# A graph attention layer: the part in front of the first batch in another order

### What is the reference?

```python
feats   = jnp.einsum('bnf,hfo->bhno', h, kernel)
f_self  = jnp.einsum('bnf,hfd->hbnd', h, attention_kernel)
f_other = jnp.einsum('bnf,hfd->hbdn', h, attention_kernel_2)
scores  = jnp.einsum('hbnd,hbdm->hbnm', f_self, f_other)
masked  = a_h * scores
masked  = jnp.where(masked >= 0, masked, 0.2 * masked) / jnp.sqrt(16.)
masked  = masked + jnp.where(a_h == 0, -1e9, 0.)
attn    = jax.nn.softmax(masked, axis=-1) * jnp.where(a_h == 0, 0., 1.)
out     = relu(attn @ feats + bias)
x       = _layernorm(x + out, axis=-1)
```

### Which lines change?

Everything acts in front of the first batch, but for the rows of ones and zeros (3 x 6144 bfloat16), which are now written through a float32 view, `ONES` being the float32 whose bits are two bfloat16 ones. The weights and the bias are loaded on ACT's queue, and the first batch's parts and stacks go there as well. SP turns each mask of the first stage as soon as it is made, and loads the next stage's edges after all 12 stack copies have landed. PE runs 12 transposes of `ident` first; its rounds write to a bank of `z` each. ACT writes part 0 straight from PSUM and squares from PSUM; VectorE subtracts from PSUM. Pool writes the rows of the stacks before it makes masks; the second `other_st` row block is written in the first batch.

```diff
@@ block.sync
             load_x(0, 0)
-            (w_proj, w_val, bias_rep loads on sp)
             for j in range(SJ):
                 load_edges(0, 0, j)
-            for k in range(3):
-                stack(0, k, 0, 0)
             for j in range(SJ):
                 sp.wait_ge(mask_made, j + 1)
                 turn(0, 0, j)
+            sp.wait_ge(stacks_in, 16 * STACK_DMAS)
+            for j in range(SJ):
                 load_edges(0, 1, j)
@@ block.gpsimd (ident is made first, as before)
+            pool.memset(other_st[0][KR:KR + 3, :, :].bitcast(F32), ONES).then_inc(ones_rows, 1)
+            pool.wait_ge(ones_rows, 1)
+            pool.memset(self_st[0][KR:KR + 3, :, :].bitcast(F32), 0.0).then_inc(shift_rows, 1)
...
+            for j in range(SJ):
+                make_mask(0, 0, j)
-            for p in range(2):
-                pool.memset(other_st[p][KR:KR + 3, :, :], 1.0).then_inc(ones_rows, 1)
-                pool.wait_ge(ones_rows, p + 1)
-            pool.memset(self_st[0][KR:KR + 3, :, :], 0.0).then_inc(shift_rows, 1)
@@ block.tensor
             pe.wait_ge(ident_ready, 1)
+            for k in range(WARM_UP):
+                nc.tensor.transpose(misc[:, 0:P], ident[:, :], ident[:, :])
             pe.wait_ge(x_in, 32)
-            for r in range(PREP_ROUNDS):
...
-                prep_round(0, r, r + 1, SPLITS)
+            for r in range(XT_ROUNDS):
+                turn_x(z[:, r, :], 0, r).then_inc(first_full, 1)
+            pe.wait_ge(weights_in, 48)
+            for r in range(NS):
+                pe.wait_ge(first_taken, min(r + 1, XT_ROUNDS))
+                project(z[:, 2 + r, :], r).then_inc(first_full, 1)
+            for r in range(2):
+                value_rows(z[:, (5, 0)[r], :], r).then_inc(first_full, 1)
...
@@ block.scalar
+            (w_proj, w_val, bias_rep loads on act)
+            def first_stack(k):
+                act.wait_ge(parts_out, 16 * (k + 1))
+                (the copies of part k, as in stack(), issued on act)
+            for r in range(XT_ROUNDS):
+                act.wait_ge(first_full, r + 1)
+                take_xT(z[:, r, :], r).then_inc(first_taken, 1)
+            for r in range(NS):
+                act.wait_ge(first_full, XT_ROUNDS + r + 1)
+                nc.scalar.copy(parts[0][:, r * W:(r + 1) * W], z[:, 2 + r, 0:W]).then_inc(first_part[0], 1)
+            act.wait_ge(first_part[0], NS)
+            act.dma_start(parts_dram[0, :, :], parts[0][:, :]).then_inc(parts_out, 16)
+            for r in range(NS):
+                act.wait_ge(first_rest, r + 1)
+                nc.scalar.activation(proj[:, r * W:(r + 1) * W], z[:, 2 + r, 0:W], ACT.Square).then_inc(first_squares, 1)
...
+            (take_values, two rounds)
+            first_stack(0)
+            for k in (1, 2):
+                act.wait_ge(first_part[k], NS)
+                act.dma_start(parts_dram[k, :, :], parts[k][:, :]).then_inc(parts_out, 16)
+                first_stack(k)
@@ block.vector
-            for k in range(SPLITS):
-                split(k)
+            for r in range(NS):
+                dve.wait_ge(first_part[0], r + 1)
+                (rest = z[:, 2 + r] - parts[0], .then_inc(first_rest, 1))
+            (the same way: parts[1] = rest, then parts[2] = rest - parts[1])
```

More of the change, by code:

```diff
@@ L1 @@
+import struct
 from contextlib import ExitStack
@@ L41 @@
 FLOOR = 2.0 ** -40
+ONES = struct.unpack("f", struct.pack("I", 0x3F803F80))[0]
 SELF_PART = (0, 0, 1, 1, 0, 2)
@@ L50 @@
 NEWTON = NS + ROOT - 1
+WARM_UP = 12
 SPLITS = 6 * NS
@@ L133, in gat_layer @@
         weights_in = sem("weights_in")
+        bias_in = sem("bias_in")
+        first_full = sem("first_full")
+        first_taken = sem("first_taken")
+        first_rest = sem("first_rest")
+        first_squares = sem("first_squares")
+        first_part = [sem(f"first_part{k}") for k in range(3)]
         x_in = sem("x_in")
@@ L305, in _ @@
                                pattern=[[-1, P]], channel_multiplier=1).then_inc(ident_ready, 1)
-            for j in range(SJ):
-                pool.memset(mask[j][:, N:NPAD].bitcast(I16), NO_EDGE_BITS).then_inc(mask_pads, 1)
             def make_mask(b, st, j):
@@ L319, in make_mask @@
                                    EDGE_BITS - NO_EDGE_BITS, NO_EDGE_BITS, ALU.mult, ALU.add).then_inc(mask_made, 1)
-            pool.wait_ge(mask_pads, SJ)
-            for j in range(SJ):
-                make_mask(0, 0, j)
+            pool.wait_ge(ident_ready, 1)
+            pool.memset(other_st[0][KR:KR + 3, :, :].bitcast(F32), ONES).then_inc(ones_rows, 1)
+            pool.wait_ge(ones_rows, 1)
+            pool.memset(self_st[0][KR:KR + 3, :, :].bitcast(F32), 0.0).then_inc(shift_rows, 1)
+            pool.wait_ge(shift_rows, 1)
             pool.memset(head_sum[:, :], 1.0).then_inc(consts, 1)
@@ L330, in _ @@
                                pattern=[[D, OW]], channel_multiplier=-1).then_inc(consts, 1)
-            pool.wait_ge(consts, CONSTS)
-            for p in range(2):
-                pool.memset(other_st[p][KR:KR + 3, :, :], 1.0).then_inc(ones_rows, 1)
-                pool.wait_ge(ones_rows, p + 1)
-            pool.memset(self_st[0][KR:KR + 3, :, :], 0.0).then_inc(shift_rows, 1)
-            pool.wait_ge(shift_rows, 1)
+            for j in range(SJ):
+                pool.memset(mask[j][:, N:NPAD].bitcast(I16), NO_EDGE_BITS).then_inc(mask_pads, 1)
+            pool.wait_ge(mask_pads, SJ)
+            for j in range(SJ):
+                make_mask(0, 0, j)
             def split(k, n):
@@ L381, in batch @@
                             pool.wait_ge(mask_made, at(b, NT, 2 * SJ))
-                            pool.memset(self_st[1 - par][KR:KR + 3, :, :], 0.0).then_inc(shift_rows, 1)
+                            pool.memset(self_st[1 - par][KR:KR + 3, :, :].bitcast(F32), 0.0).then_inc(shift_rows, 1)
                             pool.wait_ge(shift_rows, b + 2)
+                            if first:
+                                pool.memset(other_st[1][KR:KR + 3, :, :].bitcast(F32), ONES).then_inc(ones_rows, 1)
+                                pool.wait_ge(ones_rows, 2)
                         if not first:
@@ L408, in _, with turn_x, project, value_rows @@
         def _(pe):
-            def xT_round(buf, r, n):
-                pe.wait_ge(misc_free, n)
+            def turn_x(dst, buf, r):
                 for k in range(3):
                     j = 6 * r + 2 * k
-                    m = nc.tensor.transpose(misc[:, k * P:(k + 1) * P],
+                    m = nc.tensor.transpose(dst[:, k * P:(k + 1) * P],
                                             x_sb[buf][:, j:j + 2, :].rearrange("p j f -> p (j f)"), ident[:, :])
[L415 to L423, removed]
+                return m
+            def project(dst, r):
+                return nc.tensor.matmul(dst[:, 0:W], w_proj[:, :], xT[:, r * W:(r + 1) * W], start=True, stop=True,
+                                        skip_group_check=True)
+            def value_rows(dst, r):
                 for c in range(8 * r, min(8 * r + 8, NT)):
-                    m = nc.tensor.matmul(misc[:, (c - 8 * r) * HF:(c - 8 * r + 1) * HF], xT[:, c * P:(c + 1) * P],
-                                         w_val[:, :], start=True, stop=True)
-                m.then_inc(misc_full, 1)
+                    m = nc.tensor.matmul(dst[:, (c - 8 * r) * HF:(c - 8 * r + 1) * HF], xT[:, c * P:(c + 1) * P],
+                                         w_val[:, :], start=True, stop=True, skip_group_check=True)
+                return m
             def norms_round(r, n, split_done):
@@ L431, in norms_round @@
                 if r == 0:
-                    pe.wait_ge(splits, split_done - 3 * NS)
+                    if split_done:
+                        pe.wait_ge(splits, split_done - 3 * NS)
+                    else:
+                        pe.wait_ge(first_squares, NS)
                     for k in range(NS):
@@ L442, in prep_round @@
             def prep_round(buf, r, n, split_done):
+                if r >= VALS_ROUNDS:
+                    norms_round(r - VALS_ROUNDS, n, split_done)
+                    return
+                pe.wait_ge(misc_free, n)
                 if r < XT_ROUNDS:
-                    xT_round(buf, r, n)
+                    m = turn_x(misc, buf, r)
                 elif r < PROJ_ROUNDS:
-                    proj_round(r - XT_ROUNDS, n)
-                elif r < VALS_ROUNDS:
-                    vals_round(r - PROJ_ROUNDS, n)
-                else:
-                    norms_round(r - VALS_ROUNDS, n, split_done)
+                    m = project(misc, r - XT_ROUNDS)
+                else:
+                    m = value_rows(misc, r - PROJ_ROUNDS)
+                m.then_inc(misc_full, 1)
             def out_round(n):
@@ L456, in out_round @@
                 m.then_inc(misc_full, 1)
+            pe.sem_inc(misc_full, VALS_ROUNDS)
             pe.wait_ge(ident_ready, 1)
+            for k in range(WARM_UP):
```

(75 more changed lines are left out.)

### What did one profiled run look like?

How to read it: one execution, slowest core, us unless ns; L and a number is a source line. 1 busy time by engine, 2 the same in 40 slices (tenths; PEclk the granted TensorE clock), 3 DMA queues, 4 the chain that set the end, 5 groups by cost and what they waited for, 6 DMA issues and landing times.

```text
span 961.7 us, 14256 instructions
## 1 busy us (share of the span) xinstructions
PE 898.2 (93%) x5048; PEld 281.5 (29%) x5048; DVE 807.9 (84%) x1515; ACT 636.7 (66%) x1249; POOL 339.3 (35%) x301
## 2 busy tenths in 40 slices
PE   5049999999999999999999999999999999999994
PEld 3013232232323332323322233232323223222231
DVE  4638878898899878998789988998789987899994
ACT  2027766776667766776667767677667766677773
POOL 5433072421832245520733217411545208212101
PEclk9999999999999999999999999999999999999997
DMA  5696749835797639937698448877499366972000
GB/s 179 99 264 147 191 87 222 212 70 144 135 232 194 151 81 166 252 101 190 105 254 185 90 134 137 230 176 191 68 206 215 79 184 113 244 186 63 17 1 16
DMA packets 197581, 144.49 MB, mean 150 GB/s; under 512 B 176288, under 2 KB 176288, under 8 KB 197504
## 3 DMA queue, kind: packets, MB, share of 16 engines
q1 hardware_dynamic: 197504, 143.53, 63.9%
HBM read 94.03 MB, written 12.51 MB: 111 GB/s over the span
## 4 chain that ended last, share of the span: by engine, by line
PE 90%; DVE 5%; DMA 2%; SPq 1%; issue 1%; ACT 0%; POOLq 0%; POOL 0%; DVEq 0%
PE z L471 54%; PE numer L495 28%; PE misc L419 3%; PE misc L425 2%; DVE z L729 2%; DVE part L652 2%; PE misc L455 1%; DMA parts_dram<-part 1%; PE misc L435 1%; SPq L206 1%; DMA maskT<-mask 1%; DMA bias_rep<-in_L_gnn_bias 0%; PE misc L413 0%; DVE norm L665 0%; DVE ob L751 0%
## 5 line engine op out<-in xcount | busy, mean ns | idle before, releaser
L729 DVE SCALAR_TENSOR_TENSOR z<-z,maskT 128x512 f32<-128x512 f32 (+1 forms) x1152 | 725.9, 680 | 128.2 <-PE z L471 99.4
L617 ACT ACTIVATE probs<-z 128x512 f32<-128x512 f32 (+1 forms) x1152 | 595.9, 593 | 286.1 <-PE z L471 284.8
L471 PE MATMUL z<-self_st,other_st 96*128 96x512 bf16 (+3 forms) x2304 | 562.9, 379 | 22.4 <-issue 13.9
L471 PEld LDWEIGHTS z<-self_st,other_st 96*128 96x128 bf16 (+1 forms) x2304 | 185.8, 98 | 488.7 <-ACT probs L617 306.7
L495 PE MATMUL numer<-probs,vals 128*32 128x512 f32 (+1 forms) x2304 | 301.1, 595 | 0.2 <-ACT probs L617 0.2
L318 POOL TENSOR_SCALAR mask<-edges 128x1500 int16<-128x1500 f32 x96 | 138.3, 1441 | 60.6 <-DMA maskT<-mask 43.1
L362 POOL TENSOR_TENSOR cent<-yb,mean 128x256 f32<-128x256 f32 x24 | 14.7, 612 | 320.0 <-DVE mean L764 320.0
L346 POOL TENSOR_SCALAR part<-proj 128x512 bf16<-128x512 f32 x21 | 13.0, 617 | 219.4 <-ACT proj L593 219.4
L495 PEld LDWEIGHTS numer<-probs,vals 128*32 128x32 f32 x2304 | 45.3, 108 | 118.2 <-ACT probs L617 95.1
L382 POOL MEMSET self_st<- 3x6144 bf16 x7 | 36.5, 5212 | 7.7 <-PE z L471 7.5
L419 PE MATMUL misc<-xT,w_proj 64*128 64x512 f32 x48 | 29.8, 703 | 2.9 <-DMA bias_rep<-in_L_gnn_bias 1.5
(11 more groups left out here) (54 smaller groups left out, 224.2 us busy)
## 6 DMA issues: line engine op xcount, KB each, us to landing
edges<-in_adj SPq DMA_DIRECT2D x88, 750.0 KB, 5.9
parts_dram<-part SPq DMA_DIRECT2D x24, 384.0 KB, 4.9
self_st<-parts_dram SPq DMA_DIRECT2D x48, 192.0 KB, 5.3
other_st<-parts_dram SPq DMA_DIRECT2D x48, 192.0 KB, 5.9
edges<-in_adj SPq DMA_DIRECT2D x8, 468.8 KB
x_sb<-in_x SPq DMA_DIRECT2D x8, 352.0 KB
out<-cent SPq DMA_DIRECT2D x8, 352.0 KB
maskT<-mask SPq DMA_TRANSPOSE x96, 6.4
```

The source lines that it names most:

```text
L471: return nc.tensor.matmul(z[:, v % BUFS * STEP + i, 0:WIDTH[st]], other_st[par][rows, h, c * P:(c + 1) * P], self_st[par][rows, h, st * W: ...
L617: nc.scalar.activation(probs[:, g % PROBS, v % UNITS * STEP:(v % UNITS + 1) * STEP, 0:WIDTH[st]], z[:, v % BUFS * STEP:(v % BUFS + 1) * ST ...
L729: nc.vector.scalar_tensor_tensor(banks, banks, FLOOR, maskT[(par + st) % 2][:, c, 0:WIDTH[st]].unsqueeze(1).broadcast_to([P, STEP, WIDTH[s ...
```

### How fast was the old version?

| | |
|---|---|
| time, median of 3 runs | 963.24 us (962.54 to 963.36) |
| profiled execution | 963.38 us, span 961.7 us |
| PE busy | 898.2 us (93%) |
| DVE busy | 807.9 us (84%) |
| ACT busy | 636.7 us (66%) |
| Pool busy | 339.3 us (35%) |
| granted TensorE clock, mean | 0.995 of full |
| PE busy, first three of 40 slices, in tenths | 5, 0, 4 |

### What happened to the run time?

Change in run time: -1.4%.

The kernel after takes 949.17 us (median, 948.49 to 951.13) where the kernel before takes 963.17 us; the ratio is 0.9859, 95% interval 0.9842 to 0.9876, so it is 14.0 us or 1.4% faster. The profiled execution took 948.49 us with a span of 946.8 us, 14.9 us less than the span before. The granted TensorE clock was 0.994 of full (0.995 before).

A forecast was written before the change was run, and what follows sets the result against it. The prediction took the serial chain before the first masking as the bound: 18.5 + 12 + 9 + 6.5 us, plus 3 and 0.5, gives 49.5 us in place of 63.45, 14 us less. It forecast 949.2 us, range 944 to 954.5.

The forecast's parts named there:

- each microsecond of the first masking moves the end by one: In front of the first batch: the first masking of scores, at 63.45 us before, shifts the kernel's end one for one.
- the turns leave the path: Start of the kernel: masks made by about 16 us, so the four mask turns end by about 30 us beside the copies.
- the blocked cast disappears because Pool writes its rows first: VectorE's casts stood 14.16 us beside Pool's row writes; rows first, with half as many elements, remove the blocking.
- ACT is busy until about 18.5 us: ACT's queue before the copy chain: projections, value rows and squares keep ACT until about 18.5 us, an estimate.
- six copies and a store take 12 us: First piece of the copy chain on ACT's queue: 1.54 MB, estimated at 12 us.
- the turns beside them add 3 us: Copy chain: 3 us added for the mask turns that share the DMA engines with the copies.
- The next two terms, 9 and 6.5 us: Rest of the copy chain: four copies and a store 9 us, then the last two copies until scores begin 6.5 us.
- The sum, 49.5 us: First masking: 18.5 + 12 + 9 + 6.5 = 46 us, plus 3 us for turns and 0.5 us to the masking.
- The strongest way to slower: Turns and copies double the 27.5 us chain: first masking at 73.5 us, kernel about 973 us; chance of slower 0.03.

### Why was the prediction right?

The prediction took the end of the kernel to move with one moment, the first masking of scores, and added up a serial chain in front of it: the projections leave PSUM, their first part is stored to DRAM and copied back as rows of the stacks, then the second part, then the third, then scores begin. It expected 14 us less.

The main cause of the measured 14.0 us is that two pieces left this chain, and the first masking moved from 63.45 to 49.07 us. The larger piece is the four mask turns. With the turns alone put back behind the copies, the next stage's edge loads between them as before the change, the kernel took 957.91 us: by the ratios 9.4 us of the gain were lost, at the first masking 7.7 us. The smaller piece is the blocked cast in front of part 1 of the projection, whose store is now issued at 22.4 us instead of 36.4. How much of the turns' piece belongs to the edge loads was not tested.

- That each microsecond of the first masking moves the end by one: right. Over the kernels before and after and six variants the first masking lay between 48.91 and 63.45 us, and the span less that moment between 896.8 and 898.6 us.
- That the turns leave the path: right. The masks are made by 17.3 us (16 forecast), the turns are issued from 10.52 us, the last lands at 24.8 us (30 us forecast), and the first masking waits for a score, not for a mask. Moved early alone, in the kernel before, with the edge loads moved behind the copies, they gave 9.35 us.
- That the blocked cast disappears because Pool writes its rows first: right that it disappears, 14.16 us to 2.36 us for three casts, but Pool's order is not what the gain needs. With Pool's old order put back into the new kernel it took 948.27 us, the same, since the casts now run at 16.7 to 18.0 us, before Pool's rows at 18.2 us. In the kernel before, Pool's part of the change alone (the rows first and through float32, the masks behind them) gave only 6.2 us of the 14: the store that the cast had held up then took 9.10 us to land instead of 2.29, behind the copies of part 0.
- That ACT is busy until about 18.5 us and the copies start then: they start at 19.4 us. Two things end there. The value rows are out of PSUM; and the store of part 0, issued at 14.9 us, lands, since it takes 4.5 us beside the turns and took 2.3 us without them. The prediction had no such price for this store. A kernel that issued the copies before it took the value rows still began them at 19.4 us and took 949.14 us, the same. The weights of 16 KB each landed at 8.73 us, hardly sooner than before (9.27 us with the bias). The value weights took 6.2 us to land where they took 2.1 us before; now the edge loads are issued right beside them, from 2.81 us.
- That six copies and a store take 12 us, and the turns beside them add 3 us: 13.8 us together; with the turns elsewhere it took 11.4 us, so the turns cost 2.4 us. The next two terms, 9 and 6.5 us, measured 8.9 us (33.19 to 42.07) and 6.3 us (to 48.37).
- The sum, 49.5 us, against 49.07 measured. The terms' errors were +0.9 us at the start of the copies and −1.2 us in the first copies, and small ones behind. That the time forecast, 949.2 us, hit 949.17 to a tenth is luck, since these errors cancel. That the chain was the right one, with no term off by more than 1.2 us, is not.
- The strongest way to slower, that turns and copies slow each other until the chain doubles: it took 29.0 us from the first copy to the first score, where the sum had 27.5 us without the turns and 30.5 with them.
- Banks, warm-up and ACT's casts, which the prediction did not price by themselves: the kernel before with Pool's part, the early turns and ACT's queue, but without these three, took 951.12 us, 2.4 us more than the whole change by the ratios, and part of that is its wait for the bias. They gain about that or less.

The Trainium skill, "SBUF — State Buffer", section "Who interferes with whom", says that a VectorE copy or cast in a mode with two ports and a GpSimd instruction exclude each other for the whole instruction, while a `tensor_tensor` does not collide with a GpSimd instruction that only writes. The traces agree: in the kernel before, casts beside Pool's memset took up to 5.52 us in place of 0.41, while three squares (`tensor_tensor`) beside the same memset took 1.88 us, no more than the three subtractions ahead of them, most of which ran before it (1.90 us).

### What carries over to other kernels?

When several waits stand in one serial chain, the price of each is what is left when the next limit takes over: 14 us of blocked cast were worth 6.2 us, because the transfer behind it then queued behind others. Issue transfers that the near steps do not need (here the mask turns) where the DMA engines would idle: the same four turns cost 2.4 us beside other copies, nothing in a gap, and 8 to 9 us of pure waiting behind the copies with edge loads between them. Where two waits end at the same moment, the profile's chain names one of them; look at the other before you remove the first. Here the value rows and a store both ended at 19.4 us, and taking the value rows out of the way gave nothing. A change of several parts holds some that do nothing once the others are there; only undoing each one alone shows which.

### What did the runs show of the hardware?

- Small loads beside large ones on another queue: 16 KB of weights took 2.1 us to land when issued before the edges, and 5.6 to 7.7 us in the five kernels whose 750 KB edge loads were issued from the other queue 0.3 us later. That the edges are the cause was not tested by itself. The Trainium skill, "DMA: Bandwidth & Descriptors", section "Issuing engines are not separate DMA queues", says that DMAs of all issuing engines run on the same 16 DMA engines and interleave, which fits.
- A store of 384 KB beside the mask turns took 4.5, 3.3 and 3.0 us to land, issued at 14.91, 16.04 and 16.36 us in three kernels, and 2.3 us where no turn ran beside it. At 14.91 us the last edge load was on its way as well.
- A Pool memset of 3 x 6144 bfloat16 took 5.2 to 5.4 us, and the same bytes as 3 x 3072 float32 took 2.65 us: the time went by elements, not by bytes.
- Three casts needed three Pool memsets: together they took 14.16 us (3.28, 5.52 and 5.52) and ended at 36.34 us, just after the last memset (36.06 us); each of the longer two stood about one memset (5.3 us). So it seems that VectorE got one cast done in each gap between two memsets, not all three in the first.
